# The maximum of an attention unit kept in a PSUM bank instead of SBUF

## The edit

`mx` becomes the first 4 columns of bank 7, out of whose 512 columns it is reduced. The copy that makes `mh` and the subtraction that makes `ml` so read it from PSUM. Bank 7 is held until `ml` is made, and two waits of DVE change places.

```diff
@@ cross_attention_1
-    mx = k.f32(TU)
+    mx = c.ps[:, 7, 0:TU]
     mh, ml = k.bf16(TU), k.bf16(TU)
@@ pe
         def turn_peaks(v):
-            take_small((mx_made, v + 1))
+            take_small((mx_low, v + 1))
@@ dve
         def maxima(v):
             eng.wait_ge(p_ps, v + 1)
             eng.tensor_reduce(mx, c.ps[:, R_SMALL, :].rearrange("p (t n) -> p t n", n=P), AX, ALU.max).then_inc(mx_made, 1)
+            wait_if(eng, m_ps, v)
             eng.wait_ge(mx_made, v + 1)
-            wait_if(eng, m_ps, v)
             eng.tensor_copy(mh, mx).then_inc(mx_high, 1)
             eng.wait_ge(mx_high, v + 1)
             eng.tensor_tensor(ml, mx, mh, ALU.subtract).then_inc(mx_low, 1)
```

## The computation

```python
sim = jnp.einsum('bhid,bhjd->bhij', q, k) * SCALE
sim = jnp.where(mask[:, None, None, :], sim, max_neg)
attn = jax.nn.softmax(sim, axis=-1)
out = jnp.einsum('bhij,bhjd->bhid', attn, v)
out = out.transpose(0, 2, 1, 3).reshape(B, Nq, HEADS * DIM_HEAD)
return out @ Wout.T + b_out
```

## The kernel as it stood

| what | value |
|---|---|
| time, median of 3 runs | 3806.73 us (3805.34 to 3807.47) |
| the profiled execution: its time, its span | 3805.49 us, 3803.7 us |
| granted TensorE clock, mean of the span | 0.94 of full speed |
| units of the second cross attention, first to last maximum | 1605.3 to 3211.7 us, 64 of them |
| 2100 to 2500 us: PE busy, DVE, ACT, POOL | 376.81, 325.38, 245.05, 275.53 us of 400 |
| granted clock from 1700 to 3200 us | 1.00 in each stretch |
| one unit: end of ACT's copies of the scores of the pair that holds tile 7 | 2423.75 us |

### Profiler output for the unedited kernel

The page is one execution under the profiler, slowest core; times in us unless marked ns, Lnnn a source line. Parts: engine busy times, 40 slices in busy tenths (PEclk is TensorE's granted clock), DMA queues, the critical chain, the costliest instruction groups (busy, mean ns, idle before and its releaser), DMA issues. The chain is left out here.

```text
span 3803.7 us, 68033 instructions
## 1 busy us (share of the span) xinstructions
PE 3376.3 (89%) x26619; PEld 1977.6 (52%) x26619; DVE 2561.0 (67%) x5544; ACT 1947.0 (51%) x2681; POOL 1538.7 (40%) x1207
## 2 busy tenths in 40 slices
PE   5769999999997579599999999999999999779998
PEld 3555665666654367344444444444444444555555
DVE  3447777777775443488888888888888887464333
ACT  3325666666665412466666665665666665432222
POOL 1013333333330000176666667667666666310000
PEclk8768999999998769799999999999999999888999
DMA  1003333333330000201111101111110110001000
GB/s 53 1 26 80 69 75 78 72 79 72 75 71 15 0 24 1 66 18 35 35 35 35 35 20 33 35 35 35 35 35 18 35 35 9 1 11 60 1 1 12
DMA packets 90496, 139.23 MB, mean 37 GB/s; under 512 B 14464, under 2 KB 67776, under 8 KB 89408
## 3 DMA queue, kind: packets, MB, share of 16 engines
q1 hardware_dynamic: 90176, 134.87, 13.1%
HBM read 94.41 MB, written 1.05 MB: 25 GB/s over the span
## 5 line engine op out<-in xcount | busy, mean ns | idle before, releaser
L1899 PE MATMUL banks<-arena 128*128 128x512 f32 x1664 | 805.0, 604 | 3.0 <-ACT arena L2088 3.0
L2081 ACT ACTIVATE arena<-banks,arena 128x512 f32<-128x512 f32 x832 | 555.7, 685 | 468.8 <-PE banks L1874 468.8
L1833 POOL TENSOR_TENSOR arena<-arena 128x1024 f32<-128x1024 f32 x256 | 603.1, 2356 | 251.9 <-ACT arena L2088 251.0
L1080 DVE TENSOR_REDUCE arena<-banks 128x1 f32<-128x512 f32 (+1 forms) x896 | 529.8, 628 | 189.6 <-PE banks L965 184.4
L1177 ACT ACTIVATE arena<-banks 128x1024 f32<-128x1024 f32 (+1 forms) x448 | 425.1, 964 | 317.1 <-PE banks L986 314.2
L1983 DVE TENSOR_TENSOR banks<-arena,banks 128x512 f32<-128x512 f32 x640 | 443.2, 692 | 194.4 <-ACT arena L2081 180.3
L2000 DVE TENSOR_TENSOR arena<-arena,banks 128x1024 f32<-128x1024 f32 (+1 forms) x448 | 507.8, 1135 | 12.7 <-PE banks L1889 12.2
L2088 ACT ACTIVATE arena<-arena 128x1024 f32<-128x1024 f32 (+1 forms) x448 | 443.9, 991 | 117.1 <-DVE arena L2000 116.8
L1899 PEld LDWEIGHTS banks<-arena 128*128 128x128 f32 x1664 | 290.1, 190 | 223.2 <-issue 195.1
L1873 PE MATMUL banks<-arena 128*128 128x512 bf16 x832 | 316.3, 380 | 0.0
L1872 PE MATMUL banks<-arena 128*128 128x512 bf16 x832 | 316.0, 380 | 0.0
(11 more groups left out here) (345 smaller groups left out, 5505.6 us busy)
## 6 DMA issues: line engine op xcount, KB each, us to landing
arena<-in_ctxT SPq DMA_DIRECT2D x64, 800.5 KB, 5.6
arena<-arena SPq DMA_DIRECT2D x768, 50.0 KB, 2.2
arena<-in_ctx SPq DMA_DIRECT2D x32, 768.0 KB
arena<-in_m2w SPq DMA_DIRECT2D x3, 2048.0 KB, 12.5
arena<-in_xw SPq DMA_DIRECT2D x1, 2048.0 KB, 8.0
weights<-in_weights SPq DMA_DIRECT2D x1, 1918.0 KB, 7.6
arena<-in_ctx SPq DMA_DIRECT2D x32, 32.5 KB
arena<-in_m1w SPq DMA_DIRECT2D x1, 1024.0 KB, 6.3
```

The lines of the kernel that those rows point to most:

```text
L1080: eng.tensor_reduce(o, s, AX, ALU.max).then_inc(a_max, 1)
L1833: eng.tensor_tensor(part, part, tiles, ALU.add).then_inc(sums, 1)
L1899: eng.matmul(c.ps[:, R_MIX + v % 2, :], ctxn[:, b, kt * D:(kt + 1) * D], st[:, v % 2, kt, :], start=kt == 0, stop=kt == KT - 1).then_inc(m ...
L2081: eng.activation(st[:, v % 2, kt, :], c.ps[:, n % SB, :], ACT.Identity, bias=hide[:, kt, v // 2:v // 2 + 1])\
```

## Measured

Run time went down by 2.8%.

| | before | after |
|---|---|---|
| time, median | 3806.03 us (3805.05 to 3807.47, 4 runs) | 3698.53 us (3696.36 to 3699.84, 4 runs) |
| profiled execution: time, span | 3805.49, 3803.7 us | 3696.36, 3694.6 us |
| granted TensorE clock, mean | 0.94 | 0.938 |
| first to last maximum, 64 units | 1605.3 to 3211.7 us | 1597.6 to 3100.5 us |
| one unit, that stretch over 63 | 25.50 us | 23.86 us |

The ratio is 0.9717, with a 95% interval from 0.97 to 0.9734: 107.5 us less. A unit became 1.64 us shorter, and 63 times that is 103.5 us.

The account below looks back on a forecast made before the run. The prediction took TensorE to set the pace in the second cross attention, idle 1.51 us per unit behind VectorE's late shift. Removing that, 64 x 1.5 = 96 us less some 4 us for returning waits, gave 3715 us, range 3698 to 3755.

Parts of the forecast that it names:

- TensorE sets the pace, and its only large gap is one wait per unit at the spread: Second cross attention: TensorE is busy 376.81 of 400 us; nearly all it lacks is 1.51 us per unit before the spread.
- The cast and the subtraction wait for GpSimd and will take 0.18 us each: VectorE's split of the maximum: reading PSUM, both keep their time beside GpSimd, 2.4 us less per unit.
- the case that it still waited: Weaker outcome, still faster: the subtraction waits for GpSimd, its other operands being in SBUF; most of the gain stays.
- The last shift will be ready before TensorE is: End of a unit: VectorE's last shift ends at about 2425.3 us, before TensorE runs dry at 2426.05; the whole wait goes.
- 64 x 1.5 us = 96 us: Gain over the units of the second cross attention from removing TensorE's wait before the spread: 96 us.
- Some 4 us come back as waits in other places: Deduction from the 96 us gain: some 4 us for waits that return at other places.
- Bank 7, held longer, costs nothing: Its next user comes after the spread, which waits for the same subtraction already, so the longer hold costs nothing.
- The rival, a clock that falls when the gaps close, 3876 us: Second cross attention's granted clock falls from 1.00 to 0.9, its stretch takes 69 us more: 3876 us; slower had chance 0.02.

## Review

### Why the prediction was right, and which of its sizes were off

The main cause of the measured outcome: in the kernel before, VectorE's cast and subtraction of 128x4 numbers had all operands in SBUF, and neither was done before the GpSimd instruction that ran at that moment was over. The cast took 2033 ns, to the end of a 2.36 us addition for the denominators; the subtraction took 720 ns, to the end of GpSimd's next instruction, a multiplication by one that makes the hi part of a piece of the context. Reading the maximum from PSUM, each takes 162 ns. VectorE's last shift of a unit then comes before TensorE needs its bank free, where it used to come 1.5 us late, and a unit of the second cross attention shrinks from 25.50 to 23.86 us, 103.5 us in all. With the maximum left in SBUF and GpSimd's additions cut to 8 columns and its context splits moved, the cast took 170 ns and the kernel 3696.71 us against 3800.28 of the kernel before on that chip, which is the whole gain; that shows that GpSimd was the cause, and PSUM only the way around it.

Which GpSimd instruction held the subtraction is read from the kernel before (L1820 is the multiplication, L1991 the cast, L1993 the subtraction, L1833 the addition):

```profile
2423.45 0.77 POOL L1820 TENSOR_TENSOR arena<-arena,one 128x353 bf16<-128x353 f32 x1
2423.55 0.68 DVE L1993 TENSOR_TENSOR arena<-arena 128x4 bf16<-128x4 f32 x1
```

The multiplication ends at 2424.22 us and the subtraction at 2424.23. The same kernel has units in which no such multiplication follows, and one in which GpSimd is idle throughout:

```profile
3164.37 2.35 POOL L1833 TENSOR_TENSOR arena<-arena 128x1024 f32<-128x1024 f32 x1 [1.88 <-ACT arena L2088]
...
3164.71 2.03 DVE L1991 CAST arena<-arena 128x4 bf16<-128x4 f32 x1
...
3166.78 0.16 DVE L1993 TENSOR_TENSOR arena<-arena 128x4 bf16<-128x4 f32 x1
```

```profile
1606.06 0.17 DVE L1991 CAST arena<-arena 128x4 bf16<-128x4 f32 x1
...
1606.27 0.16 DVE L1993 TENSOR_TENSOR arena<-arena 128x4 bf16<-128x4 f32 x1
```

Over the 64 units of that trace, 63 casts end 0.02 to 0.03 us after an addition, and the one beside an idle GpSimd takes 0.17 us; 60 subtractions end 0.01 to 0.03 us after a multiplication, and the four with none beside them take 0.16 us.

The Trainium skill, page "SBUF — State Buffer", section "Who interferes with whom", states this as a rule: VectorE shares one pair of SBUF ports with GpSimd; a `cast` can take a mode that needs this pair too, a `tensor_tensor` with both inputs in SBUF contends with a GpSimd instruction that reads SBUF, and whoever comes second waits for the whole instruction of the other. The traces agree: in the kernel before, 63 of 64 casts and 60 of 64 subtractions ended 0.01 to 0.03 us after the GpSimd instruction that they overlapped. The same section says that a `tensor_reduce` never contends on this chip, and here two reductions in a row kept 0.69 us beside an addition.

Point by point:

- *TensorE sets the pace, and its only large gap is one wait per unit at the spread.* Right: after the change it is busy for 400.00 of 400 us, and that wait is gone.
- *The cast and the subtraction wait for GpSimd and will take 0.18 us each.* Right, 0.162 us each. The subtraction was the less certain half, since its second input and its output stay in SBUF; it no longer waits. The prediction gave for the case that it still waited that most of the gain would stay; that size was too high. With both its inputs in SBUF and only the cast's work done from PSUM, the subtraction took 1.30 us, and the kernel 3750.15 us, 50 us less than the kernel before on that chip: about half of the gain.
- *The last shift will be ready before TensorE is.* Right, by 0.65 us. An unused SBUF-to-SBUF cast put behind the subtraction, 1.33 us long, used up that slack and cost TensorE 0.39 us of idle time in the unit shown and the kernel some 31 us.
- *64 x 1.5 us = 96 us.* Low by 7.5 us. The idle time of a matmul in the waits is counted from the modelled end of the one before, 0.38 us after its start, while the next matmul follows 0.22 us after that start when nothing holds it: each gap was 0.16 us longer than its row said. 1.51 + 0.16 = 1.67 us, against 1.64 measured.
- *Some 4 us come back as waits in other places.* This step failed: over 1400 us TensorE's matmuls show one wait, 1.3 us long. The other engines had room: VectorE is busy for 308.72 of 400 us, ScalarE for 263.18, GpSimd for 295.15.
- *Bank 7, held longer, costs nothing.* Right: that part and the exchanged waits alone gave a ratio of 1.001 (0.9996 to 1.0024) to the kernel before.
- *The rival, a clock that falls when the gaps close, 3876 us.* It did not happen: the granted clock is 1.00 before and after in this stage, though TensorE went from 94% to 100% busy.

Some 4 us of the 107.5 lie outside the units and are not explained. The profiled execution of the kernel after reached its first maximum 7.7 us sooner, in code that the diff doesn't touch, and took 2.1 us more behind the last; the kernel with only bank 7 held longer and the waits exchanged, which gained nothing, reached its first maximum at 1602.8 us against 1605.3, and the one with only the cast's work done from PSUM at 1597.1. I take it for variation of the earlier stages; this was not tested. These 4 us, the 7.5 of the gap and the 4 that did not come back are 15.5 of the 16.5 us by which the forecast of 3715 us was too high; the rest is rounding and the 0.7 us between the two medians of the kernel before (3806.73 and 3806.03). The mechanism was right, but that the measured 3698.53 us still lies in the range, 0.53 us above its lower end, is luck: all these misses pointed the same way.

### What to carry to other kernels

Look for VectorE operations whose mean is many times that of their shape (here 2033 ns beside a 178 ns reciprocal of the same 128x4), and lay the end of each beside GpSimd's rows: ends that coincided to 0.03 us were waits for GpSimd here, and no wait row names them, as they are counted as busy time. Look for the partner of each operation by itself: the cast waited for an addition, the subtraction behind it for the GpSimd instruction that followed. Giving such an operation a PSUM source took the wait away, but all the small SBUF-only operations in a row have to be moved: with the cast's work alone moved, the subtraction took 1.30 us, and one harmless cast put back cost 31 us. What it is worth is the idle time of the pacing engine that the chain behind it causes, 1.64 us of 2.43 here; beyond that a shorter chain gave nothing more.

### What the runs showed of the hardware beyond that

The kernel with the added cast shows GpSimd's additions faster, with the same operands and sizes. Its groups, 1700 to 3000 us:

```profile
L1835 POOL TENSOR_TENSOR arena<-arena 128x1024 f32<-128x1024 f32 x212 | 423.0, 1995 | 207.9 <-ACT arena L2092 207.9
L1832 POOL TENSOR_TENSOR arena<-arena 128x1024 f32<-128x1024 f32 x53 | 125.2, 2363 | 224.9 <-ACT arena L2092 224.9
...
L1841 POOL TENSOR_TENSOR arena<-arena 128x512 f32<-128x512 f32 x53 | 67.4, 1272 | 4.2
L1838 POOL TENSOR_TENSOR arena<-arena 128x512 f32<-128x512 f32 x53 | 57.7, 1090 | 3.9
```

In the changed kernel, over the same stretch, the same four lines of the program are L1833, L1830, L1839 and L1836:

```profile
L1833 POOL TENSOR_TENSOR arena<-arena 128x1024 f32<-128x1024 f32 x217 | 511.7, 2358 | 140.4 <-ACT arena L2088 140.4
...
L1830 POOL TENSOR_TENSOR arena<-arena 128x1024 f32<-128x1024 f32 x55 | 130.0, 2364 | 188.8 <-ACT arena L2088 188.8
...
L1839 POOL TENSOR_TENSOR arena<-arena 128x512 f32<-128x512 f32 x54 | 68.9, 1277 | 4.2
...
L1836 POOL TENSOR_TENSOR arena<-arena 128x512 f32<-128x512 f32 x54 | 68.4, 1267 | 3.9
```

The added tile of 8 bytes moved `part`, the running sum, by 8 bytes against `st`, the tiles. The two lines that add `st` to `part` took 15% and 14% less; L1832, which adds `st` to `st`, and L1841, which adds the halves of `part`, kept their time. Removing `mx` in the change had moved `part` by 16 bytes and changed nothing (2356 and 2358 ns). So in this kernel the relative place of the two inputs mattered to such an addition; why, and which distances are good, was not tried.
